# Folding the query and key weights one head per product, in tiles of 64 rows by 32 columns

### What does this kernel compute?

```python
x = x + xattn(layernorm(x), ctx_768, ...)
# self-attention: H = 16 heads, L = 64, C = 256
q_lat = (x @ Wq_down).reshape(b, t, H, L)
q_c = jnp.einsum('bthl,ld->bhtd', q_lat, Wq_up_c)
q_e = jnp.einsum('bthl,ld->bhtd', q_lat, Wq_up_e)
# k_c, k_e likewise from Wk_down; v = einsum(v_lat, Wv_up)
x = x + ffn(layernorm(x), gate_w, ...)
```

### What does the change do?

The products of the query and key weights are made one head at a time: 64 rows by 32 columns instead of 128 by 64. Even heads go to one bank and odd heads to another; the host reorders the columns of the down projections, so that each parity lies in one half of the rows. Both banks of q are filled together, then both of k, then `spread_max(0)`, then the products of v, then the transposes. VectorE copies folds 1, 3, 6 and 8, and ScalarE the other six. VectorE does its two additions of the output bias between its second and third copy.

```diff
+BY_SCALAR, BY_VECTOR = (0, 2, 4, 5, 7, 9), (1, 3, 6, 8)
...
-        for i in range(5):
-            takes(("fold", i), fold_out, i + 1)
+        for i in range(4):
+            takes(("fold", i), *fold_copied(i))
         takes(("spread", 0), mb_ready, 1)
-        for i in range(5, 10):
-            takes(("fold", i), fold_out, i + 1)
+        for i in range(4, 10):
+            takes(("fold", i), *fold_copied(i))
...
+            fold_copy(0)          # ScalarE
+            fold_copy(2)
             mb_copy(0)
+            fold_copy(4)
+            fold_copy(5)
+            fold_copy(7)
+            fold_copy(9)
...
             pair_max(0)           # VectorE
+            def fold_copy(i):
+                dve.wait_ge(fold_done, i + 1)
+                dve.tensor_copy(fold_place(i), bank_at["fold", i][:, :]).then_inc(fold_out_v, 1)
+            fold_copy(1)
+            fold_copy(3)
             ...
             for tt in range(TT):
                 link(dve.tensor_tensor(xs[:, tt, :], xs[:, tt, :], bb[:, :], ALU.add))
+            fold_copy(6)
+            fold_copy(8)
...
-                    for k in range(4 * half, 4 * half + 4):
-                        o = ps[64 * (k % 2):64 * (k % 2) + 64, (k // 2 % 2) * C:(k // 2 % 2 + 1) * C]
-                        ins = mm(o, (bdq, bdk)[w][:, :, :].rearrange("p h d -> p (h d)"), wdt_s[:, w, k, :], start=True, stop=True)
+            def fold_products(w):
+                to = [bank_free("fold", 2 * w + b) for b in range(2)]
+                for a in range(2):
+                    for r in range(4):
+                        for b in range(2):
+                            ins = mm(to[b][32 * r:32 * r + 32, a * C:(a + 1) * C], (bdq, bdk)[w][head(b), b, :], wdt_s[head(b), w, 4 * a + r, :],
+                                     start=True, stop=True)
+                            if a and r == 3:
+                                ins.then_inc(fold_done, 1)
...
-            for i in range(5):
-                fold(i)
+            fold_products(0)
+            fold_products(1)
             spread_max(0)
+            fold_values()
             for i in range(5, 10):
-                fold(i)
+                fold_turned(i)
...
+def heads_by_parity(w):
+    return w.T.reshape(2, AH // 2, AL, C).transpose(1, 0, 2, 3).reshape(AH * AL, C)
```

More of the change, by code:

```diff
@@ L309, in perceiver @@
         const_ready, bd_zero, bd_ready = sem("const_ready"), sem("bd_zero"), sem("bd_ready")
-        fold_done, fold_out = sem("fold_done"), sem("fold_out")
+        fold_done, fold_out, fold_out_v = sem("fold_done"), sem("fold_out"), sem("fold_out_v")
         ln_ready, sd_ready, xn_ready, xt_done, xt_ready = (
@@ L347, in perceiver, with fold_copied @@
         ring, bank_at, free_when, last_use = list(range(6)), {}, {}, {}
+        def fold_copied(i):
+            return (fold_out_v, BY_VECTOR.index(i) + 1) if i in BY_VECTOR else (fold_out, BY_SCALAR.index(i) + 1)
         def takes(what, release, count):
@@ L425, in pv_to, with fold_place @@
             return u // NU * JT + min(2 * (u % NU) + 2, JT)
+        def fold_place(i):
+            if i < 5:
+                w, half = divmod(i, 2)
+                return wdt_s[:, w, 2 * half:2 * half + 2, :].rearrange("p g c -> p (g c)")
+            if i < 9:
+                return weff["qk"[(i - 5) // 2]][:, (i - 5) % 2, :]
+            return weff["v"][:, :, :].rearrange("p a c -> p (a c)")
         def place_free(engine, u):
@@ L698, in _ @@
             load_table(ACT.Exp)
-            for i in range(5):
-                w, half = divmod(i, 2)
+            def fold_copy(i):
                 act.wait_ge(fold_done, i + 1)
-                act.activation(wdt_s[:, w, 2 * half:2 * half + 2, :], bank_at["fold", i][:, :].rearrange("p (g c) -> p g c", g=2),
-                               ACT.Copy).then_inc(fold_out, 1)
+                act.activation(fold_place(i), bank_at["fold", i][:, :], ACT.Copy).then_inc(fold_out, 1)
+            fold_copy(0)
+            fold_copy(2)
             mb_copy(0)
[L706 to L709, removed]
+            fold_copy(4)
+            fold_copy(5)
+            fold_copy(7)
+            fold_copy(9)
             def exp_unit(u):
@@ L1301, in spread_max @@
                 ins.then_inc(mb_done, 1)
[L1303 to L1308, removed]
-                ps = bank_free("fold", i)
-                if i < 4:
-                    w, half = divmod(i, 2)
-                    for k in range(4 * half, 4 * half + 4):
-                        o = ps[64 * (k % 2):64 * (k % 2) + 64, (k // 2 % 2) * C:(k // 2 % 2 + 1) * C]
-                        ins = mm(o, (bdq, bdk)[w][:, :, :].rearrange("p h d -> p (h d)"), wdt_s[:, w, k, :], start=True, stop=True)
[L1315 to L1325, removed]
@@ new lines, in fold_values, with fold_turned @@
+            def fold_values():
+                ps = bank_free("fold", 4)
+                for k in range(8):
+                    o = ps[32 * (k % 4):32 * (k % 4) + 32, (k // 4) * C:(k // 4 + 1) * C]
+                    ins = mm(o, bdv[:, :, :].rearrange("p h d -> p (h d)"), wdt_s[:, 2, k, :], start=True, stop=True)
+                ins.then_inc(fold_done, 1)
+            def fold_turned(i):
+                w, ct = divmod(i - 5, 2)
+                ps = bank_free("fold", i)
+                pe.wait_ge(fold_out, w + 1)
+                if w < 2:
+                    pe.wait_ge(fold_out_v, w + 1)
+                for b in range(4):
+                    g, c = (b, ct) if i < 9 else (b % 2, b // 2)
+                    ins = pe.transpose(ps[:, b * P:(b + 1) * P], wdt_s[:, w, g, c * P:(c + 1) * P], ident[:, :])
@@ L1345, in _ @@
             pe.wait_ge(gsel_ready, 6)
-            for i in range(5):
-                fold(i)
+            pe.wait_ge(bd_ready, 4)
+            pe.wait_ge(wdt_in, 48)
+            fold_products(0)
+            fold_products(1)
             spread_max(0)
+            fold_values()
             for i in range(5, 10):
-                fold(i)
+                fold_turned(i)
             pe.wait_ge(vp_out, len(VG))
@@ L1672 @@
         "w_k": two_parts(g["L0_xattn_w_k"]), "w_v": two_parts(g["L0_xattn_w_v"]), "w_out": g["L0_xattn_w_out"], "b_out": g["L0_xattn_b_out"],
-        "wdT0": g["L0_attn_Wq_down"].T, "wdT1": g["L0_attn_Wk_down"].T, "wdT2": g["L0_attn_Wv_down"].T,
+        "wdT0": heads_by_parity(g["L0_attn_Wq_down"]), "wdT1": heads_by_parity(g["L0_attn_Wk_down"]), "wdT2": g["L0_attn_Wv_down"].T,
         "up0": g["L0_attn_Wq_up_c"], "up1": g["L0_attn_Wq_up_e"], "up2": g["L0_attn_Wk_up_c"],
```

### What does the profiler show before the change?

The page is one execution under the profiler, slowest core; times in us unless marked ns, Lnnn a source line. Parts: engine busy times, 40 slices in busy tenths (PEclk is TensorE's granted clock), DMA queues, the critical chain, the costliest instruction groups (busy, mean ns, idle before and its releaser), DMA issues.

```text
span 423.2 us, 9099 instructions
## 1 busy us (share of the span) xinstructions
PE 411.6 (97%) x3601; PEld 334.4 (79%) x3601; DVE 322.9 (76%) x599; ACT 240.9 (57%) x461; POOL 177.1 (42%) x110
## 2 busy tenths in 40 slices
PE   8899999999999999999999999999899999999997
PEld 7678776666677877876665676677699999999997
DVE  4588638888977779668999767548459899998883
ACT  4676385444554553455445756436567847777650
POOL 1556004888665566635888688705000000000000
PEclk9999999999999999999999999999999999999999
DMA  7974000000000000010000000499103626660000
GB/s 238 239 229 126 0 2 2 2 0 2 2 2 2 1 2 2 2 50 2 2 2 0 2 2 2 171 311 364 47 2 114 214 97 213 212 211 2 2 2 25
DMA packets 18938, 30.64 MB, mean 72 GB/s; under 512 B 2448, under 2 KB 14992, under 8 KB 18896
## 3 DMA queue, kind: packets, MB, share of 16 engines
q1 hardware_dynamic: 18768, 29.79, 21.9%
q0 software_dynamic: 128, 0.26, 0.3%
HBM read 29.79 MB, written 0.26 MB: 71 GB/s over the span
## 4 chain that ended last, share of the span: by engine, by line
PE 87%; DVE 3%; ACT 3%; DMA 3%; POOL 2%; issue 1%; SPq 0%; DVEq 0%; POOLq 0%
PE bank L1385 14%; PE bank L1370 12%; PE bank L1281 10%; PE bank L1261 7%; PE bank L1613 6%; PE bank L1618 6%; PE bank L1614 6%; PE bank L1291 4%; PE bank L1636 3%; PE bank L1635 3%; PE bank L1638 3%; PE bank L1477 2%; DMA wraw<-w_k 2%; PE bank L1268 1%; DMA raw<-ctxT 1%
## 5 line engine op out<-in xcount | busy, mean ns | idle before, releaser
L922 DVE TENSOR_REDUCE mx<-bank 128x1 f32<-128x512 f32 (+1 forms) x144 | 87.5, 659 | 19.4 <-PE bank L1291 19.1
L966 DVE TENSOR_TENSOR ering<-bank,mb 128x512 f32<-128x512 f32 (+1 forms) x128 | 79.4, 664 | 20.6 <-PE bank L1370 15.9
L724 ACT ACTIVATE ering<-ering 128x512 f32<-128x512 f32 (+1 forms) x128 | 74.3, 614 | 22.4 <-DVE ering L966 22.3
L584 POOL TENSOR_TENSOR esum<-esum,ering 128x1024 f32<-128x1024 f32 (+1 forms) x32 | 74.4, 2324 | 15.4 <-ACT ering L724 12.8
L584 POOL TENSOR_TENSOR esum_odd<-esum_odd,ering 128x1024 f32<-128x1024 f32 (+1 forms) x26 | 61.0, 2346 | 24.2 <-ACT ering L724 22.8
L1385 PE MATMUL bank<-ering,v 128*64 128x256 f32 (+1 forms) x560 | 69.1, 386 | 0.0
L1370 PE MATMUL bank<-qh,ks 64*128 64x256 f32 (+1 forms) x560 | 63.5, 286 | 0.9 <-DVE ering L966 0.8
L676 ACT ACTIVATE ks<-bank 128x512 fp32r<-128x512 f32 (+1 forms) x36 | 20.8, 577 | 67.4 <-PE bank L1281 67.4
L1370 PEld LDWEIGHTS bank<-qh,ks 64*128 64x128 f32 (+1 forms) x560 | 48.1, 184 | 9.4 <-issue 7.9
L1385 PEld LDWEIGHTS bank<-ering,v 128*64 128x64 f32 (+1 forms) x560 | 36.9, 136 | 23.3 <-issue 5.7
L1613 PE MATMUL bank<-xh,gu_l 128*128 128x256 f32 x180 | 47.2, 284 | 0.0
(11 more groups left out here) (217 smaller groups left out, 869.7 us busy)
## 6 DMA issues: line engine op xcount, KB each, us to landing
wgu<-exp_wgu SPq DMA_DIRECT2D x8, 1408.0 KB, 6.9
wd<-exp_wd SPq DMA_DIRECT2D x8, 640.0 KB, 7.3
wdt_s<-wdT SPq DMA_DIRECT2D x3, 1024.0 KB, 8.4
raw<-ctxT SPq DMA_DIRECT2D x3, 512.0 KB, 6.0
wgu<-base_wgu SPq DMA_DIRECT2D x1, 1408.0 KB, 7.4
wd<-exp_wd SPq DMA_DIRECT2D x16, 64.0 KB, 7.5
raw<-ctxT SPq DMA_DIRECT2D x6, 128.0 KB, 6.8
wd<-base_wd SPq DMA_DIRECT2D x1, 640.0 KB, 9.6
```

The costliest lines, as they stand in the source:

```text
L584: pool.tensor_tensor(acc_e, acc_e, ering[n % RING][0:r, :, part, :], ALU.add).then_inc(summed, 1)
L724: act.activation(e, e, ACT.Exp, scale=XD ** -0.5).then_inc(e_ready, 1)
L922: dve.tensor_reduce(mx[:, k, c:c + 1], bank_at["look", p, c, k][:, 0:keys_of(c)], AX_X, ALU.max).then_inc(pr_max, 1)
L966: dve.tensor_tensor(ering[u % RING][0:r, h, 0:n, :], bank_at["scores", u, h][0:r, 0:n * T].rearrange("p (n t) -> p n t", n=n), top_of, ALU ...
```

### How fast was the old version?

| what | value |
|---|---|
| median of 3 runs | 424.36 us (423.18 to 424.58) |
| the profiled execution: its time, its span | 425.29 us, 423.2 us |
| busy in the span: TensorE, VectorE, ScalarE, GpSimd | 97%, 76%, 57%, 42% |
| granted TensorE clock | 1.0 (full) |
| chain that ended last, share by engine | TensorE 87%, VectorE 3%, ScalarE 3%, DMA 3%, GpSimd 2% |

### What happened to the run time?

The kernel needs nearly the same time, 0.4% less.

| kernel | median | ratio to the kernel before, 95% interval |
|---|---|---|
| before | 424.10 us (422.98 to 424.58, 6 runs) | |
| after | 422.13 us (421.57 to 423.69, 6 runs) | 0.996 (0.9943 to 0.9977) |

A forecast was written before the change was run, and what follows sets the result against it. TensorE was taken to bound the kernel where the change acts: products 1.7 us less, 0.2 us given back, VectorE's copies keeping pace, in sum 1.5 us less. Forecast 422.8 us, range 422.0 to 424.3 us.

The forecast's parts named there:

- The products: 1.7 us less: q and k products on TensorE: 64 records at 26 to 27 ns, 1.7 us with a short drain, against 3.60 us.
- 0.2 us given back, for the maxima and for the second bank: Around the products: spread of the maxima right behind them and a second free bank at the start, 0.2 us for both.
- ScalarE would have held the gain back without VectorE's help: Fold copies: with TensorE alone sped up, ScalarE, whose last fold copy ended at 62.12, would have held the gain back.
- The copies alone give about 0.4 us: Fold copies: if only four records overlap, products take as long as before and the copies alone give about 0.4 us.
- What is saved should reach the end: After this stage: chain nearly all TensorE, no load at a fixed time waits, so the saving should reach the end.
- The sum: Whole kernel: 1.5 us less, 422.8 us predicted; faster by over 0.3% given 0.57, within 0.3% 0.35.
- The main term: q and k products on TensorE: 1.7 us less, from small records, eight under way instead of two.
- The copies' term: Fold copies: four of ten on VectorE let both engines keep pace with the transposes; alone about 0.4 us.
- The other side: q and k products: 64 records at 112 ns take 7.2 us, kernel near 427.8 us; slower by over 0.3% given 0.08.
- The case of only four together: q and k products: only four records overlap, products take as long as before, copies alone give about 0.4 us.

### Why was the prediction right, and where it was not?

The main cause: the old products of the query and key weights were block-diagonal, two heads at once, so half of what they multiplied was zeros. One head per product in tiles of 64 rows by 32 columns does the same folds in 64 records that start eight together, where 32 records started two together, at 215 to 216 ns from group to group: 8 groups in place of 16, and 1.96 us in place of 3.60. With these products alone, all copies left on ScalarE, the kernel ran at 0.9963 of before (0.9943 to 0.9984) and the stretch from the first product to the first subtraction of the main loop was 7.65 us, as in the full change, where it was 9.25 before. With the copies alone, the old products kept, it ran at 1.0003 (0.9988 to 1.0018) and took 9.37 us. With products one head wide but all 128 rows deep it ran at 1.0015 (0.9998 to 1.0032), and the products took 3.66 us: halving the columns alone gains nothing. In all of these the stretch starts at the first product. In the full change that product itself came 0.14 us later behind the last matmuls for the maxima, which are unchanged. From those to the first subtraction, the stage became 1.46 us shorter, 8.28 us in place of 9.74.

*The products: 1.7 us less.* The step took 26 to 27 ns for each record, from another stage with four tiles of 32 columns, hence 1.7 us and a short drain against 3.60 us. It holds: the products took 1.96 us, 1.64 less, and the matmul that follows them started 1.89 us behind the first where it had started 3.60 behind, 1.71 less. The pace is not even, though: 26.9 ns is 215 ns for eight starts, most of them 6 to 11 ns apart. The Trainium skill, "TensorEngine Tiling (Array Packing)", section "Tiling Modes", lists two tiles for 128 by 64, four for 128 by 32 and eight for 64 by 32; the traces agree, with groups of two, four and eight records.

*0.2 us given back, for the maxima and for the second bank.* This term was right in size, and half right in what makes it up. The second bank cost 0.14 us: the first product started 0.63 us behind the last matmuls for the maxima instead of 0.49. It is 0.63 in every kernel that fills both banks of q together, and 0.49 in those that fill one bank first: the second bank held the last values, and ScalarE's copy of them ended 0.15 us ahead of the first product. The maxima cost nothing, though narrowly. They were done at 53.23 + 0.19 = 53.42 us and the spread started at 53.58, 0.31 us behind the start of the last product; in the kernel with all even heads ahead of the odd ones it followed the last product at the same distance, and there 0.44 us had passed since the maxima. What the spread cost was its new place between the products: with the old products in the new order the transposes began 5.20 us behind the first product, and 5.10 before. The working is then 1.71 - 0.10 - 0.14 = 1.47 us, against the 1.46 measured.

*ScalarE would have held the gain back without VectorE's help.* This step failed. With all copies on ScalarE, the next keys' copy started 0.04 us behind TensorE's last matmul, and the stretch was 7.65 us all the same. The prediction saw ScalarE's copies end the chain before the change and took ScalarE to be at its limit there. It was not. In that trace too the copy started 0.04 us behind TensorE's last matmul (62.02 and 61.98), and on the way there ScalarE had waited 0.26, 0.27 and 0.42 us for TensorE's products, 0.95 us in all. When the products came earlier these waits closed, and the copies closed up: one that had waited took 0.60 us, while the eleven in a row came 0.49 us apart. From the start of the first copy to that of the next keys it was 62.02 - 55.18 = 6.84 us before and 58.36 - 52.98 = 5.38 with all copies on ScalarE, 1.46 us less: the waits and about 0.5 us from the closer row. The two engines still met at the end, so ScalarE has no slack left; whether it would hold back a TensorE that is faster still was not tried. The expectation for that kernel, about 0.5 us of the gain given back, was wrong in the same way, with 0.54 us for a copy.

*The copies alone give about 0.4 us.* Wrong for the same reason: with the copies moved and the old products kept, the stretch was 0.12 us longer, and the time showed no difference.

*What is saved should reach the end.* It did, past two small effects that nobody forecast and that cancel. From the first subtraction to the end of the span, before took 423.2 - 63.02 = 360.2 us and after 419.8 - 59.34 = 360.5. About 0.27 us of this arises at one place, early in the self-attention, where ScalarE copies the rotated keys. The timeline of the kernel with the new products and all copies on ScalarE, then that of after (start us, us, engine line, with the idle time ahead):

```profile
277.14 1.02 PE L1508 MATMUL bank<-kb,tab 128*128 128x512 f32 x2
...
278.26 0.60 ACT L798 ACTIVATE k2r<-bank 128x512 fp32r<-128x512 f32 x1 [3.43 <-PE bank L1508]
```

```profile
277.13 1.02 PE L1516 MATMUL bank<-kb,tab 128*128 128x512 f32 x2
...
278.52 0.60 ACT L800 ACTIVATE k2r<-bank 128x512 fp32r<-128x512 f32 x1 [3.71 <-PE bank L1516]
```

The matmul before it is at the same time in both, and the copy starts 0.26 us later in after. The idle time was 3.71 us in the profiles of all kernels with four copies on VectorE, and 3.43 us in those with all copies on ScalarE, the kernel before among them. The chain books the pause as "issue" of 0.32 us on ScalarE, which names no releaser. So moving the copies costs this quarter of a microsecond within the span.

It is won back outside the span. The device time is longer than the span, before by 425.29 - 423.2 = 2.1 us and after by 421.57 - 419.8 = 1.8. Over all recorded runs the difference is 2.06 to 2.21 us in the kernels with all copies on ScalarE (mean 2.13) and 1.75 to 1.86 in those with four copies on VectorE (mean 1.80): 0.33 us less, without an overlap of the two groups. Why the pause appears and why the time outside the span shrinks is open. By these numbers the full change is worth 1.46 - 0.27 + 0.33 = 1.5 us and the products alone 1.46 us, so moving the copies neither costs nor gains anything that the times could show.

*The sum.* Forecast was 1.5 us less and 422.8 us. The stage gave 1.46 us and the records come to 1.5 in all; the median fell by 1.97, from 424.10 to 422.13 us. With the products alone the medians lay 1.54 us apart (423.81 and 422.27). The intervals, 1.0 to 2.4 us for the full change, hold 1.5; the rest of the 1.97 is no work of the change that a trace shows, and the first stage alone, by the estimate from the spans, ends anywhere between 51.4 and 54.5 us. The main term, its mechanism and the 0.2 us given back were right. The copies' term had no ground, which cost the sum nothing, and that the two unforeseen effects cancel is luck.

*The other side.* Had small tiles overlapped no better than the old ones, 64 records would have taken 7.2 us. The groups of eight rule that out. The case of only four together is what the tiles of 128 rows by 32 columns showed: 3.66 us, without gain, and without the 0.4 us that the copies were to give.

### What carries over to other kernels?

Where small products are packed block-diagonally to fill the array, look at what multiplies zeros: tiles cut to the true rows and columns run together, and the price is the number of groups times the time of one group, whatever the number of records. An engine that ends the chain need not be at its limit: look how close behind the other engine it came (0.04 us here), and upstream for waits on that engine. Before moving work off it, take away those waits and count its work at the pace that it keeps without them (0.49 us a copy, not 0.60). And when a first stage hangs on loads, compare a later stage by itself, but from the last instruction that the change leaves alone: here the profiled spans differed by 3.4 us, the stretch from the first changed instruction by 1.60, and the stage by 1.46.

### What did the runs show of the hardware?

Records of TensorE for different halves of the rows do not start strictly in the program's order. With all even heads of q ahead of all odd ones in the program, records still started eight together every 215 ns, and of 32 records the one that signals the first finished bank, 16th at the latest in program order, was the 28th to start. The order still cost a little: for k the odd half began one group late, and the products took 2.25 us instead of 1.96. How far ahead the engine can look was not tried.
